# First batch's queries and keys fetched in the projection stage, and GpSimd's mask terms spread over four heads

**Profiler page.** One profiled execution on the slowest core, in us unless ns is written; L12 is line 12 of the kernel. 1 busy time (PEld: TensorE's weight loads), 2 busy tenths in 40 slices (PEclk: granted clock), 3 DMA queues, 4 the chain that ended last, 5 costly groups with the idle time before them and its releaser, 6 DMA issues. The chain is left out here.

```text
span 2968.2 us, 111409 instructions
## 1 busy us (share of the span) xinstructions
PE 2532.7 (85%) x41104; PEld 1764.0 (59%) x41104; DVE 2464.3 (83%) x11808; ACT 1218.4 (41%) x4106; POOL 1557.6 (52%) x4198
## 2 busy tenths in 40 slices
PE   4478888888888888888888787999999988999999
PEld 4346666666666666666666654666666654444444
DVE  7989999999999999999999567999999976555454
ACT  3243333333333333333333247999999960000000
POOL 6845656566565666556655225777777765000000
PEclk7599999999999999999999998999999999999999
DMA  4100000000000000000000052111111110000000
GB/s 186 44 20 3 10 10 10 3 10 10 10 6 8 10 10 10 4 11 10 10 3 10 24 197 63 48 48 48 41 41 48 44 72 1 28 0 29 0 29 14
DMA packets 43608, 88.10 MB, mean 30 GB/s; under 512 B 7136, under 2 KB 23776, under 8 KB 41312
## 3 DMA queue, kind: packets, MB, share of 16 engines
q1 hardware_dynamic: 36048, 62.58, 6.5%
q10 hardware_dynamic: 4752, 10.49, 0.9%
q0 software_dynamic: 2304, 8.39, 0.9%
HBM read 64.66 MB, written 16.78 MB: 27 GB/s over the span
## 5 line engine op out<-in xcount | busy, mean ns | idle before, releaser
L228 PE MATMUL rest<-Tl,CW 128*128 128x56 f16 x16384 | 618.4, 190 | 316.3 <-DVE Tl L494 316.3
L228 PEld LDWEIGHTS rest<-Tl,CW 128*128 128x128 f16 x16384 | 503.1, 97 | 562.0 <-DVE Tl L494 558.3
L347 ACT ACTIVATE Tf<-X 128x32 f32<-128x32 f32 x768 | 176.1, 229 | 780.5 <-DVE X L538 780.5
L625 POOL TENSOR_TENSOR G<-X,Dr 128x32 f32<-128x32 f32 x768 | 205.9, 268 | 302.2 <-DVE X L499 274.4
L1138 DVE CUSTOM_DVE_ANT_0 negL<-Lps,negC 128x512 f32<-128x512 f32 x512 | 332.6, 684 | 35.5 <-PE Lps L1028 34.8
L1104 ACT ACTIVATE Pr<-negL,nM 128x512 f32<-128x512 f32 x512 | 340.8, 717 | 30.1 <-DVE nM L1138 29.8
L1041 PE MATMUL Tps<-idS,Pr 128*128 128x128 f32 x2048 | 290.9, 287 | 1.1 <-ACT Pr L1104 1.1
L217 PE MATMUL main<-Th,CW 128*128 128x56 f16 x8224 | 264.2, 189 | 10.3 <-DVE CW L450 10.3
L1041 PEld LDWEIGHTS Tps<-idS,Pr 128*128 128x128 f32 x2048 | 229.0, 145 | 60.9 <-issue 58.2
L1158 DVE TENSOR_TENSOR PT<-Tps,PT 128x512 f16<-128x512 f32 x384 | 252.7, 684 | 4.4 <-ACT PT L1112 3.9
L627 POOL TENSOR_SCALAR gm<-X 128x32 f32<-128x32 f32 x768 | 227.3, 296 | 43.0
(11 more groups left out here) (141 smaller groups left out, 5385.5 us busy)
## 6 DMA issues: line engine op xcount, KB each, us to landing
stage<-w_up SPq DMA_DIRECT2D x8, 1024.0 KB, 4.7
qk<-qkp ACTq DMA_DIRECT2D x32, 256.0 KB, 2.3
wstage<-moe_up POOLq DMA_DIRECT2D x16, 512.0 KB, 5.7
QR<-qk SPq DMA_DIRECT2D x128, 64.0 KB, 2.2
KR<-qk SPq DMA_DIRECT2D x128, 64.0 KB, 2.2
W2m<-w_down SPq DMA_DIRECT2D x1, 4096.0 KB, 13.3
stage<-x_tb SPq DMA_DIRECT2D x16, 256.0 KB, 2.7
x<-stage SPq DMA_DIRECT2D x16, 256.0 KB, 2.1
```

The source lines that it names most:

```text
L228: last = pe.matmul(rest[:, m], CW[:, 0, k, m * P:(m + 1) * P], Tl[:, k:k + 1, :].to_broadcast([P, REP, B]), start=(m == 0 and k == 0), sto ...
```

**Starting point.**

| what | us |
|---|---|
| median of 3 runs | 2974.14 (2973.91 to 2975.04) |
| the profiled execution | 2969.96 |
| its span, first to last instruction | 2968.2 |
| busy in the span: PE, DVE, POOL, ACT | 2532.7, 2464.3, 1557.6, 1218.4 |
| projection's first transfer issued | at 1701.5 |
| attention's first transfer issued | at 1781.7 |
| first score of attention | at 1795.5 |
| first `negate_and_max` of batch 7 | at 2346.55 |

**Task.**

```python
x = x + _L0_ffn_ref(_L0_cond_ref(cond_2048, cond_2048, x, coupling, bias), W1, W2, W3)
x = x + _L1_ffn_ref(_L1_cond_ref(x, cond_2048, Wq, Wk, Wv, b), router_w, gate_proj, up_proj, down_proj)
```

```python
Q, K, V = (proj(Wq), proj(Wk), proj(Wv))
att = jnp.einsum('bhqd,bhkd->bhqk', Q, K) * (1.0 / math.sqrt(Dh))
att = att + b[0]
att = att * m + (1.0 - m) * NEG_INF        # m = mask[:, None, None, :], NEG_INF = -1e30
att = jax.nn.softmax(att, axis=-1)
y = jnp.einsum('bhqk,bhkd->bhqd', att, V)
```

**Change tried.**

1. `QR`, `KR`, `qk_in` and `load_qk` are declared ahead of the projection, and the 32 transfers of batch 0 are issued by SP in the projection block, behind its loop over the inputs and a wait for the four stores of batch 0 (`qk_out[0]` starts at 64). The attention block no longer issues them.
2. For room in SBUF `kf` becomes a view of the weight staging tile `wst`, and `negC` becomes two tiles, the second declared in attention. DVE waits for its own split of the weights (`w_lo`) before it writes `kf`.
3. The four instructions of `mask_terms` go to heads 3, 7, 11 and 12 of the batch, one each.

```diff
@@ projection
+                sp.wait_ge(qk_out[0], 128)
+                for half in range(2):
+                    load_qk(sp, 0, half)
...
+            kf = wst[:, 0:2].rearrange("p a c n -> p a (c n)")
...
+                dve.wait_ge(w_lo, 1)
                 dve.tensor_scalar(kf[:, 0], masks[:, 0], -1.0, 1.0, ALU.mult, ALU.add).then_inc(first_mask, 1)
@@ attention, sync
             sp.dma_start(mrow[:], mask[1].partition_broadcast(P)).then_inc(in_mask, 16)
-            for half in range(2):
-                load_qk(sp, 0, half)
@@ attention, gpsimd
-            def mask_terms(b):
-
-                nc_b = negC[:, b % 2]
-                pool.wait_ge(in_mask, 16 * b)
-                pool.wait_ge(s_neg, 64 * (b - 1) + AHEAD)
-                pool.tensor_scalar(nc_b, mrow[:], -1.0, 1.0, ALU.mult, ALU.add).then_inc(negc_t, 1)
-                pool.wait_ge(negc_t, 3 * b + 1)
-                pool.tensor_scalar_mul(nc_b, nc_b, NEG).then_inc(negc_t, 1)
-                pool.tensor_scalar(mt[:], mrow[:], b0S[:, 0:1], None, ALU.mult).then_inc(negc_t, 1)
-                pool.wait_ge(negc_t, 3 * b + 3)
-                pool.tensor_tensor(nc_b, nc_b, mt[:], ALU.subtract).then_inc(negc_ok, 1)
+            def mask_terms(b, part):
+
+                nc_b = negC[b % 2][:]
+                if part == 0:
+                    pool.wait_ge(in_mask, 16 * b)
+                    pool.wait_ge(s_neg, 64 * (b - 1) + AHEAD)
+                    pool.tensor_scalar(nc_b, mrow[:], -1.0, 1.0, ALU.mult, ALU.add).then_inc(negc_t, 1)
+                elif part == 1:
+                    pool.wait_ge(negc_t, 3 * b + 1)
+                    pool.tensor_scalar_mul(nc_b, nc_b, NEG).then_inc(negc_t, 1)
+                elif part == 2:
+                    pool.tensor_scalar(mt[:], mrow[:], b0S[:, 0:1], None, ALU.mult).then_inc(negc_t, 1)
+                else:
+                    pool.wait_ge(negc_t, 3 * b + 3)
+                    pool.tensor_tensor(nc_b, nc_b, mt[:], ALU.subtract).then_inc(negc_ok, 1)
...
-                if h == 12 and b + 1 < B:
-                    mask_terms(b + 1)
+                if h in (3, 7, 11, 12) and b + 1 < B:
+                    mask_terms(b + 1, (3, 7, 11, 12).index(h))
```

More of the change, by code:

```diff
@@ L694, in attention, with load_qk @@
         V = sb("V", [P, B, DC, NH, VW], F16)
-        negC = sb("negC", [P, 2, D])
+        negC = [sb("negC0", [P, D])]
+        QR = sb("QR", [P, NH // 2, D], F16)
+        KR = sb("KR", [P, NH // 2, D], F16)
+        qk_in = [sem("qk_in0"), sem("qk_in1")]
+        def load_qk(sp, b, half):
+            for tensor, dst in ((0, QR), (1, KR)):
+                for par in range(2):
+                    for slot in range(4):
+                        part = slot % 2 if tensor == 0 else slot // 2
+                        row = par * 64 + slot * 16
+                        sp.dma_start(dst[row:row + 16, half * 4:(half + 1) * 4, :],
+                                     qk_heads[b, tensor, half, par, part]).then_inc(qk_in[half], 16)
         b0S = sb("b0S", [P, 1])
@@ L714, in attention @@
             qkp = sb1("qkp", [P, 2, 2, 2, 2, D], F16)
-            kf = sb1("kf", [P, 2, D])
+            kf = wst[:, 0:2].rearrange("p a c n -> p a (c n)")
             masks = sb1("masks", [P, B, D])
@@ L840, in _ @@
                 dve.wait_ge(first_mask, 2)
-                dve.scalar_tensor_tensor(negC[:, 0], kf[:, 0], NEG, kf[:, 1], ALU.mult, ALU.subtract).then_inc(first_mask, 1)
+                dve.scalar_tensor_tensor(negC[0][:], kf[:, 0], NEG, kf[:, 1], ALU.mult, ALU.subtract).then_inc(first_mask, 1)
                 dve.wait_ge(first_mask, 3)
@@ L865, in attention @@
         idS = sb("idS", [P, P])
-        QR = sb("QR", [P, NH // 2, D], F16)
-        KR = sb("KR", [P, NH // 2, D], F16)
         mrow = sb("mrow", [P, D])
+        negC.append(sb("negC1", [P, D]))
         mt = sb("mt", [P, D])
@@ L880, in attention @@
         Ops = [ctx.enter_context(nc.psum_tensor(f"Ops{i}", [P, DC, 128], F32)) for i in range(2)]
-        in_id, qk_in = sem("in_id"), [sem("qk_in0"), sem("qk_in1")]
+        in_id = sem("in_id")
         in_mask, negc_t, negc_ok = sem("in_mask"), sem("negc_t"), sem("negc_ok")
@@ L894, in attention @@
         KD = DC - 1
[L896 to L904, removed]
         QKI = 16 * 16
@@ L1137, in negate_and_max @@
                 dve.wait_ge(s_exp, n - 3 + AHEAD)
-                dve.tensor_tensor_reduce(out=negL[:, qt, :], in0=Lps[qt % 2][:, :], in1=negC[:, b % 2], scale=1.0,
+                dve.tensor_tensor_reduce(out=negL[:, qt, :], in0=Lps[qt % 2][:, :], in1=negC[b % 2][:], scale=1.0,
                                          scalar=3.0e38, op0=ALU.add, op1=ALU.min,
```

**Estimate beforehand.** DVE was taken to set the pace at 4.72 us a head, with stalls behind the lumped mask terms and an idle start of attention on top. Gains of 21.1 + 11.7 = 32.8 us from 2974.14 gave 2941.3, range 2937 to 2950.

**After the run.** Run time went down by 1.2%.

The changed kernel takes 2939.97 us (median of 4 runs, 2939.44 to 2940.03), the kernel before 2974.27. The ratio is 0.9884 with a 95% interval of 0.9867 to 0.9901, a gain of 34.3 us by the medians; 2941.3 was forecast. Its profiled execution took 2940.03 us, 29.9 less than the profiled one before; here 32.8 was forecast.

A forecast was written before the change was run, and what follows sets the result against it.

The forecast's parts named there:

- The stalls of head 14: Late `split_last` behind lumped mask instructions stalls PE; spreading gains 2.85 us in batches 1 to 6, 3.98 in batch 0.
- the rest of the 2.85, 0.9 us, is the clock: At a masked batch's end, 1.94 us are PE's stall and 0.9 us its lower clock afterwards.
- The margin: Largest `split_last` delay with spread masks, at step 9: 1.55 us against an allowed 1.60, so it fits by 0.05.
- slack: How late `split_last` on GpSimd may be without any cost to PE: 1.60 us.
- cushion: PE idles 0.23 us on DVE before a score each step, so stalls up to that should be made up.
- The start: Attention's first score at 1783.8 instead of 1795.53 with batch 0 loaded in the projection: a gain of 11.7 us.
- The ramp: Attention's first heads: whatever the clock does after PE's shorter pause is worth at most 1 us either way.
- The difference of 4.2 us: Median of the kernel before lies 4.2 us above its profiled execution; carried along into the forecast time.
- PE's idle time: PE's 15.1 us of idle before `values`, in 8 waits in attention, would be gone.
- Rival 1: Delay past 1.60 plus 0.23 in steps 9 to 11 stalls PE: 2943 to 2950, or 2962.4 if dear; chance 0.14.
- Rivals 2 to 4: Start gains half, 2947 (0.08); late mask row, 2976 or more (0.02); lump not the stall's cause, 2962.4 (0.03).
- The port rule: Port sharing with VectorE could stretch GpSimd's moved mask instructions; 3.5% on part 1 would use up 0.05 us.

The follow-up runs named there:

- second profile of before: The kernel before, profiled again with no edit: median 2973.34 us, profiled run 2973.41 us.
- Masks only: Changed kernel with the 32 transfers of batch 0 back at the start of attention, mask instructions still spread: 2952.21 us, ratio 0.9930 to the kernel before.
- loads only: Changed kernel with its four mask instructions back in one piece at head 12: 2961.26 us, ratio 0.9955 to the kernel before.
- masks 3, 11, 12, 13: Changed kernel with the second to fourth mask instructions at heads 11, 12 and 13: 2939.50 us, ratio 0.9884 to the kernel before.
- masks 3, 8, 11, 12: Changed kernel with the second mask instruction at head 8 instead of head 7: 2947.67 us, ratio 0.9910 to the kernel before.
- ramp filled: Changed kernel with identity loaded in the projection, 18 products at its end, and added products in attention's first three steps: 2935.10 us.
- masks left out: Changed kernel without the four mask instructions for batches 1 to 7, which take batch 0's mask terms: 2937.17 us, ratio 0.9889 to the kernel before.
- identity early: Changed kernel with the identity loaded in the projection too, ahead of the 32 transfers: 2938.72 us.

**Why the prediction was right.**

The time, 2939.97, lies 1.3 us from the forecast. That the total is so close is in part luck, since runs of the kernel before spread over 8 us; the steps carry more than the total. By its steps:

- **The stalls of head 14.** Right in cause and size. Batches 1 to 6 gave 471.38 - 454.30 = 17.08 us, 17.1 forecast. In batch 0 the second profile of before gives 80.42 - 76.42 = 4.00 at equal ramps, 3.98 forecast; against the first profile it is 2.49, since that one had a ramp 1.5 shorter. Masks only and loads only show that this term belongs to the mask edit alone.
- **What a stall costs.** The step "the rest of the 2.85, 0.9 us, is the clock" was mis-sized: loads only measures 1.59 for the stall and 1.24 for the clock, as PE makes up more of its idle time than I gave it. The sum of the two, which the forecast used, was not touched.
- **The margin.** The delay at step 9 was forecast as 1.55, and the slack as 1.60 with a cushion of 0.23. GpSimd and PE in batch 3 of the changed kernel:

```profile
2050.72 1.49 POOL L955 TENSOR_SCALAR negC<-negC 128x512 f32<-128x512 f32 x1
2052.27 0.61 POOL L999 CAST PT<-last_f 128x512 f16<-128x512 f32 x1
2055.19 2.77 POOL L971 TENSOR_SCALAR wstage<-wstage 128x1024 f32<-128x1024 f32 x1
2057.91 0.61 POOL L999 CAST PT<-last_f 128x512 f16<-128x512 f32 x1
```

```profile
2059.86 0.29 PE L1065 MATMUL Ops<-V,PT 128*128 128x66 f16 x4
...
2060.65 0.39 PE L1038 MATMUL Lps<-KR,QR 64*128 64x512 f16 x1 [0.17 <-DVE nM L1148]
```

  The cast of step 8 comes 38.99 us into its batch, where the on-time one of masks 3, 11, 12, 13 comes 38.24 in; so the casts at 2052.27 and 2057.91 are late by 0.75 and 0.75 + 2057.91 - 2052.27 - 4.72 = 1.67. The second mask instruction ends 2052.21 and the cast follows it by 0.06 instead of starting 0.05 before its end; that gap is the 0.1 missing in my sum. 1.67 is past the slack of 1.60: `values` starts at 2059.86 where 2055.07 + 4.72 = 2059.79 was due. PE waits 0.07 longer, and its idle time before the next score shrinks from 0.24 to 0.17. DVE notices nothing. The forecast was saved by the cushion, and masks 3, 8, 11, 12 shows what lies beyond it.
- **The start.** 13.87 us from the block's first transfer to the first score became 1.96, a gain of 11.9; 11.7 forecast. The second profile of before had 13.34, so 11.4 to 11.9. The last of the 32 transfers was issued by 1769.3 instead of 1767, which cost nothing. The score itself came at 1784.68 and not at 1783.8, because the block began 1.06 later.
- **The ramp.** "Worth at most 1 us either way" was too narrow. It was reasoned from heads 0 and 1 of one profile; heads 1 to 3 of the changed kernel take 6.26, 5.60 and 5.10 us, where that profile had 6.05, 4.68 and 4.72. In all, eleven profiles (all but ramp filled) have ramps of 18.1 to 20.7 us, and the changed kernel's is 1.5 longer than that of the profile that I worked from.
- **The difference of 4.2 us** between the profile and the median of before, which I carried along, is no constant. The changed kernel's is 0.1. Against the first profile the terms sum to 11.9 + 2.5 + 17.1 = 31.5; 1.1 us went ahead of attention and 0.5 behind it, which leaves 29.9. Against the second profile they are 11.4 + 4.0 + 16.8 = 32.2, with 1.4 ahead of attention on the gaining side, and 33.4 in all after 0.2 behind it. The forecast of 32.8 lies between them. The medians' 34.3 is 0.9 above the second; where these 0.9 arise no trace shows, and it is within what runs of one kernel differ by.
- **PE's idle time.** "15.1 gone" was wrong by the 2.0 at the stage's end. I took the eighth wait for a small one; it is as long as the others, and costs what it did.

Rival 1 came nearest, but its condition, a delay past 1.60 plus 0.23, was not met: the peak was 1.67, and the 0.07 us that PE waited were made up at once. Rivals 2 to 4 did not occur. The mask row's first reload in the loop was issued 7.0 us into its batch and landed in time: part 0 ran 17.7 us in, as forecast, in each of batches 1 to 6 (1879.6 against a batch start at 1861.86).

The port rule weighed in the prediction: the second mask instruction in its new place did not stretch, as its line shows:

```profile
L955 POOL TENSOR_SCALAR negC<-negC x7: 1488/1488/1489, 1823.8 to 2278.0; 128x512 f32<-128x512 f32 x7
```

1488 to 1489 ns in all seven, beside DVE at 98% busy in batch 3, and 1487 to 1491 in the old place. The Trainium skill's page "Advanced Engine Details and Errata", section "VectorE Performance Modes", says that GpSimd's instructions and VectorE's two-port ones block each other, and gives the two-port modes only where source and destination are both in SBUF. DVE's elementwise instructions in attention all read PSUM (`Lps`, `Tps` or `Ops`). So the trace does not contradict the rule, and no run here tests it; the prediction applied it to instructions that by this section it does not cover.

**What to carry to other kernels.**

Where an engine off the critical path serves one that is on it, carry its lateness through the steps, with the slack read as the distance from the end of its work to the use; a lump that exceeds it stalls, and the same work in pieces that stay under it is free; masks 3, 8, 11, 12 were pieces too and did not. Look for the second cushion, the waits that the served engine already has. A stall of PE has two prices, its own and that of the clock behind it, and the second varied from 0 to 2.5 us between batches of loads only; and the profile at hand is one draw, so an effect of a few us is compared stage by stage, over more than one profile.

**What the runs showed of the hardware.**

- After a pause, PE at 1.2 GHz and 91% busy (13.16 of 14.40 us) did not get its clock back for 14 us in the changed kernel; the window is

```profile
1784.70:1799.10 14.40, 13.16 (x40) 6.62 (x41) 10.50 (x28) 9.91 (x16) 1.93 (x3) 0.50 0.29 86
```

  In other profiles of the same heads it came back 8.0 to 9.1 us after the first score (the first profile of before, masks left out, and masks 3, 8, 11, 12), and in identity early after 17.1. In masks left out the first row is up to its return:

```profile
1782.90:1790.80 7.90, 7.01 (x19) 2.89 (x20) 5.72 (x16) 5.20 (x8) 0.39 (x1) 0.50 0.53 165
1790.90:1798.00 7.10, 5.73 (x60) 3.73 (x59) 6.06 (x17) 6.79 (x13) 2.39 (x3) 1.00 0.00 0
```

  I had expected neither the length nor the spread. The Trainium skill's page "TensorE: Matmul & The Clock Gate", Part 1, says that how many products run at the low clock varies from run to run of one kernel; two profiles of the kernel before agree, with the clock back 9.1 and 14.2 us after the first score and ramps of 18.25 and 19.65 us.
- Keeping PE busy through a pause did not hold the clock; it fell behind the first two scores, when head 0 left gaps of 0.2 to 0.7 us between products. Filling these gaps as well did hold it, in the one profile taken of that.
- GpSimd's multiplication by one constant takes 1.49 us on 128x512, while the one with two operators, multiply and add, takes 0.62 on the same shape. I used both numbers without asking why; no experiment was made on it.
- One and the same idle time of 1.9 to 2.0 us left the clock at 2.4 GHz in three batches of loads only and dropped it in four.
